# Stage borders of a block-attention, local-attention and feed-forward kernel: common stops replaced by waits for last readers

### Which function is being tuned?

```python
def layernorm(x): return (x - mean(x)) / sqrt(var(x) + 1e-5)      # over the last axis

def L0_attn(x, W_qkv, W_out, b_out):          # blocks of 128 rows, one head of 1024
    q, k, v = split(x @ W_qkv, 3)
    p = softmax_causal(blk(q) @ blk(k).T * 1024**-0.5)            # within a block
    return (p @ blk(v)) @ W_out.T + b_out

def layer(x, wqkv, qs, ks, wo, lg, lb, w1, b1, w2, b2):           # run twice
    q, k, v = split(shift_token(x) @ wqkv, 3)                      # 8 heads of 64
    q, k = rotary_xpos(l2norm(q) * qs, l2norm(k) * ks)
    x = x + local_attention(q, k, v, window=512) @ wo
    h = layernorm(shift_token(x)) * lg + lb
    a, g = split(h @ w1 + b1, 2)                                   # 2 * 2730 columns
    return x + (a * gelu(g)) @ w2 + b2

# x is (4, 8192, 1024) float32
x = x + L0_attn(layernorm(x), ...)
x = x + layer(layer(layernorm(x), ...), ...)
```

### Which lines change?

The wait on `left` goes from all stages. The tensors of the stages are laid out in another order, so that what a stage needs first lies over what the one before is done with first, and the first writer of a buffer waits for its last reader by name. At the end of each stage the plan gets steps of the next one: loads of transposed rows and rotary tables, constants, row fetches, norms and the eight transposes of the first feed-forward group. The second layer's wqkv gets SBUF of its own beside the stage's other tensors, w1 is split in four tensors, and w1, w2 and that wqkv are loaded in slices of 128 rows from GpSimd's queue instead of in few large transfers from ScalarE's.

```diff
@@ plan_attn
-        ring = [0]
+        ring = [1]
@@ side
+                if j == NB:
+                    seq += [one("consts"), one("fetch", 0, 0), one("fetch", 0, 1)]
+                if g == NG - 1:
+                    seq += [one("row", 0, i), one("fetch", *mlp_rows[i + 2])]
+                    seq += [one("w1", 1, kc) for kc in (2 * i, 2 * i + 1)]
...
-        for j in range(b_lo, b_lo + 2):
-            add("xload", j)
-        if li > 0:
-            add("wa")
-        for j in range(b_lo + 2, b_lo + 4):
-            add("xload", j)
-        add("x", b_lo)
+        if li == 1:
+            add("x", b_lo)
...
+        for kc in range(8):
+            add("w1", 2, kc)
         for i in range(len(groups[last])):
-            for _ in out_p(last, i):
-                pass
+            if i < 2:
+                for c in range(4 * i, 4 * i + 4):
+                    add("turn", 0, c)
+            for nh in range(2):
+                add("p", last, i, nh, nh)
             add("st", last, i)
@@ plan_mlp
+        def weights():
+            for kc in range(8):
+                add("w1", 3, kc)
+                yield 1
+            for kc in range(NCH):
+                add("w2", kc)
+                yield 1
...
+                if li == 0 and pr == 21 and gi == len(groups) - 1:
+                    add("ahead")
+                    for kc in range(8):
+                        add("wa", kc)
...
-            weave(paced(both(gi), pieces if gi > 0 else iter(()), 7), 43 + len(groups[gi]) * 6, side, 4400.0)
+            main = paced(both(gi), pieces, 7) if gi > 0 else paced(both(gi), weights(), 1)
+            weave(main, 43 + len(groups[gi]) * 6, side, 4400.0)
@@ sync_block
-    e.drain().then_inc(*K.left.up("block", "sync"))
+        elif name == "ahead":
+            e.wait_ge(*K.t_q(NG - 1, 7))
+            e.wait_ge(*K.sg[3]("xf"))
+            for j in range(4):
+                sync_xload(K, e, 0, 0, j)
+            e.wait_ge(*K.t_s(NG - 1))
+            e.dma_start(out=K.A[0].qsk[:], in_=K.qsk_in[0]).then_inc(*K.c[2].up("qsk", 0, by=16))
+            for j in range(4):
+                sync_table(K, e, 0, 0, j)
@@ gpsimd_block
+        elif name == "ahead":
+            e.wait_ge(*K.c[2]("qsk", 0))
+            for j in range(3):
+                gpsimd_x(K, e, 0, 0, j)
@@ sync_attn, step "r"
+            if j == b_lo:
+                for k in range(NB - 4, NB):
+                    if li == 0:
+                        e.wait_ge(*K.st[k % 4]("x1", k))
...
+                if li == 1:
+                    load_wo(K, e, 1)
@@ tensor_attn
-    e.wait_ge(K.left.sem, 5 * (1 + 2 * li))
-    e.wait_ge(*K.wa[0](li))
+    e.wait_ge(*(K.wa[2](1, 7) if li else K.wa[0](0)))
@@ new
+def load_w1(K, e, li, part, kc):
+    M = K.M[li]
+    lo, w = W1CUT[part] * 256, w1_width(part)
+    if kc == 0:
+        e.wait_ge(*narrow_end(K, "w1", li, part))
+        if part == 1:
+            e.wait_ge(*K.t_z("v", li, NB - 1))
+        if part == 2:
+            e.wait_ge(*K.t_sc(li, NG - 1, 3))
+        if part == 3:
+            e.wait_ge(*K.t_av(li, NG - 1, 3, 1))
+    e.dma_start(out=M.w1[part][:, kc * w:(kc + 1) * w], in_=K.sw1[li][kc * 128:(kc + 1) * 128, lo:lo + w]).then_inc(
+        *K.w[part].up("w1", li, kc, by=16))
+
+def tensor_turn(K, e, li, b_lo, gi, c):
+    M = K.M[li]
+    tb = M.TB[c % 2]
+    if gi == 0 and c == 0:
+        e.wait_ge(*K.v_o(li, NG - 1, 3, 1))
+        e.wait_ge(*K.v_p(li, NB - 4, 1))
+    elif c == 0:
+        e.wait_ge(*K.v_h(li, gi - 1, 6))
+    for i in range(len(mlp_groups(b_lo)[gi])):
+        m = e.transpose(tb[:, i * 128:(i + 1) * 128], M.hb[i][:, c * 128:(c + 1) * 128], K.ident[:])
...
@@ sync_mlp
+        elif name == "ahead":
+            e.wait_ge(*K.t_up(0, len(groups) - 1, 21, 0))
+            e.wait_ge(*K.sg[3]("m"))
+            for j in range(4, 8):
+                sync_xload(K, e, 1, 4, j)
...
@@ scalar_mlp
-        if name == "weights":
...
-            for k in range(2):
-                e.wait_ge(*narrow_end(K, "w2", li, k))
-                e.dma_start(out=M.w2[:].rearrange("p (g n) -> p g n", g=NCH)[:, k * 11:(k + 1) * 11, :],
-                            in_=K.sw2[li][k * 1408:(k + 1) * 1408, :].rearrange("(g p) n -> p g n", p=128)).then_inc(
-                    *K.w[4 + k].up("w2", li, by=16))
@@ gpsimd_mlp
+        elif name == "w1":
+            load_w1(K, e, li, *a)
+        elif name == "w2":
+            kc = a[0]
+            if kc == 0:
+                for j in range(NB - 4, NB):
+                    e.wait_ge(*K.st[j % 4]("o", li, j))
+            if kc in (0, 11):
+                e.wait_ge(*narrow_end(K, "w2", li, kc // 11))
+            e.dma_start(out=M.w2[:, kc * 1024:(kc + 1) * 1024], in_=K.sw2[li][kc * 128:(kc + 1) * 128, :]).then_inc(
+                *K.w[4 + kc // 11].up("w2", li, kc, by=16))
+        elif name == "wa":
+            kc = a[0]
+            if kc == 0:
+                e.wait_ge(*narrow_end(K, "qkv", 1, 0))
+                e.wait_ge(*K.v_g(0, len(groups) - 1, 21))
+            e.dma_start(out=K.A[1].wqkv[:, kc * 1536:(kc + 1) * 1536],
+                        in_=K.sqkv[1][kc * 128:(kc + 1) * 128, :]).then_inc(*K.wa[2].up(1, kc, by=16))
```

More of the change, by code:

```diff
@@ L205, in plan_attn @@
         ga = 1
-        ring = [0]
+        ring = [1]
         back = [iter(())]
+        mlp_rows = [(gi, i) for gi, gr in enumerate(mlp_groups(OWN_B if li else 4)) for i in range(len(gr))]
         whole = set()
@@ L241, in slot @@
                 yield from one("n", j - 1)
-            if j + 1 < NB:
+            if j + 1 < NB and (li == 1 or j >= 2):
                 yield from one("x", j + 1)
@@ L428, in __init__ @@
     def __init__(self, k, sb, ps):
+        self.UP = [ps(f"p_up{i}", [128, 512]) for i in range(2)]
         self.QP = [ps(f"p_qp{i}", [128, 512]) for i in range(2)]
+        self.YP = [ps(f"p_yp{i}", [128, 512]) for i in range(2)]
         self.SC = ps("p_sc", [128, 512])
         self.TB = ps("p_tb", [128, 1024], BF16)
[L432 to L435, removed]
+        self.wm = sb("p_wm", [128, 8 * 1024], BF16)
+        self.xhT = [sb(f"p_xhT{i}", [128, 8 * 512], BF16) for i in range(2)]
+        self.xh = [sb(f"p_xh{i}", [128, D], BF16) for i in range(8)]
+        self.qT = sb("p_qT", [128, 8 * 512], BF16)
+        self.boutr = sb("p_boutr", [128, D])
+        self.pb, self.pT = sb("p_pb", [128, 512], BF16), sb("p_pT", [128, 512], BF16)
+        self.mcaus = sb("p_mcaus", [128, 128], BF16)
+        self.uT, self.wvo = sb("p_uT", [128, 8 * 512], BF16), sb("p_wvo", [128, 8 * 1024], BF16)
         self.tk, self.to = k.wA[:, 0:8192], k.wA[:, 8192:16384]
@@ L455, in __init__ @@
         pfx = f"a{li}_"
+        self.SC = [ps(pfx + f"sc{i}", [128, 1024]) for i in range(2)]
         self.PR = [ps(pfx + f"pr{i}", [128, 512]) for i in range(3)]
-        self.SC = [ps(pfx + f"sc{i}", [128, 1024]) for i in range(2)]
         self.AV = ps(pfx + "av", [128, 512])
[L459 to L462, removed]
@@ L463, in __init__ @@
-        self.xT = [sb(pfx + f"xT{i}", [128, D], BF16) for i in range(8)]
+        if li == 0:
+            self.wqkv, self.wo = k.wA[:, 0:12288], k.wA[:, 12288:16384]
+            self.xT = [sb(pfx + f"xT{i}", [128, D], BF16) for i in range(8)]
+        else:
+            self.wqkv = sb(pfx + "wqkv", [128, 12288], BF16)
+            self.xT = [k.wA[:, i * D:(i + 1) * D] for i in range(8)]
         self.tabr = [sb(pfx + f"tr{i}", [128, 256]) for i in range(8)]
         self.tabm = [sb(pfx + f"tm{i}", [128, 256]) for i in range(3)]
-        self.kT = [sb(pfx + f"kT{i}", [128, 4 * 512], BF16) for i in range(3)]
@@ L467, in __init__ @@
-        self.qT = [sb(pfx + f"qT{i}", [128, 4 * 512], BF16) for i in range(2)]
-        self.vw = [sb(pfx + f"vw{i}", [128, 4 * 8 * 66], BF16) for i in range(4)]
[L469 to L473, removed]
+        self.qsk = sb(pfx + "qsk", [128, 256])
@@ new lines, in __init__ @@
+        self.sq = [sb(pfx + f"sq{i}", [128, D]) for i in range(2)]
+        if li == 0:
+            self.t1 = [sb(pfx + f"t1{i}", [128, D]) for i in range(2)]
+            self.t2 = [sb(pfx + f"t2{i}", [128, D]) for i in range(2)]
+        else:
+            self.t1 = [k.wA[:, 8192 + i * 2048:10240 + i * 2048].bitcast(F32) for i in range(2)]
+            self.t2 = [k.wA[:, 12288 + i * 2048:14336 + i * 2048].bitcast(F32) for i in range(2)]
+        self.qn = [sb(pfx + f"qn{i}", [128, D], BF16) for i in range(3)]
@@ new lines, in __init__ @@
+        self.nr = [sb(pfx + f"nr{i}", [128, 32]) for i in range(2)]
+        if li == 1:
+            self.kT = [sb(pfx + f"kT{i}", [128, 4 * 512], BF16) for i in range(3)]
+            self.qT = [sb(pfx + f"qT{i}", [128, 4 * 512], BF16) for i in range(2)]
+        self.mul, self.nb = sb(pfx + "mul", [128, 256], BF16), sb(pfx + "nb", [128, 8])
+        self.vw = [sb(pfx + f"vw{i}", [128, 4 * 8 * 66], BF16) for i in range(4)]
+        if li == 0:
```

(159 more changed lines are left out.)

216 lines of the change are left out of this document (61 added, 155 removed).

### What does the profiler show before the change?

How to read it: one execution, slowest core, us unless ns; L and a number is a source line. 1 busy time by engine, 2 the same in 40 slices (tenths; PEclk the granted TensorE clock), 3 DMA queues, 4 the chain that set the end, 5 groups by cost and what they waited for, 6 DMA issues and landing times.

```text
span 3575.1 us, 46815 instructions; the slowest of 8 cores (3540.7 to 3575.1 us)
## 1 busy us (share of the span) xinstructions
PE 3155.7 (88%) x18442; PEld 1513.6 (42%) x18442; DVE 1520.5 (43%) x2715; ACT 863.2 (24%) x1324; POOL 1092.9 (31%) x988
## 2 busy tenths in 40 slices
PE   5877886778965999999999968888499999999999
PEld 2433442334423444444444533444244444444446
DVE  2556654768852222322232227888332223222222
ACT  1111111546641111111111115666211111111111
POOL 4355546434411122212212115444021222212212
PEclk9989897889987999999999989999699999999999
DMA  9766659777766343343423245767642221212202
GB/s 186 149 158 177 167 156 173 110 158 164 182 171 217 80 103 92 84 100 91 100 73 78 71 111 110 153 158 184 195 174 77 74 86 65 77 70 78 83 30 83
DMA packets 343597, 433.53 MB, mean 121 GB/s; under 512 B 208850, under 2 KB 243922, under 8 KB 342354
## 3 DMA queue, kind: packets, MB, share of 16 engines
q1 hardware_dynamic: 291138, 327.23, 32.6%
q0 software_dynamic: 38736, 70.27, 12.9%
q10 hardware_dynamic: 13504, 33.03, 2.8%
HBM read 303.30 MB, written 173.02 MB: 133 GB/s over the span
## 4 chain that ended last, share of the span: by engine, by line
PE 73%; DVE 10%; DMA 4%; SPq 3%; ACT 3%; issue 3%; ACTq 2%; POOL 2%; POOLq 0%; DVEq 0%
PE m_pu L1483 35%; PE m_pd L1498 18%; PE a_pr L1157 5%; PE p_qp L786 4%; PE p_yp L840 3%; DVE a_pT L1279 2%; PE a_pr L1223 2%; PE a_av L1206 1%; ACTq L1590 1%; ACT a_pT L1348 1%; DMA wA<-WkT 1%; PE p_yp L770 1%; DVE p_den L895 1%; PE a_sc L1179 1%; DVE a_nr L1268 1%
## 5 line engine op out<-in xcount | busy, mean ns | idle before, releaser
L1483 PE MATMUL m_pu<-wA,m_w1b 128*128 128x512 bf16 (+3 forms) x4752 | 978.6, 367 | 0.0
L1483 PEld LDWEIGHTS m_pu<-wA,m_w1b 128*128 128x128 bf16 x4752 | 463.3, 98 | 495.3
L1603 ACT ACTIVATE wA<-m_pu,m_b1c 128x512 bf16<-128x512 f32 (+3 forms) x378 | 250.7, 664 | 1612.3 <-PE m_pu L1483 1612.2
L1157 PE MATMUL a_pr<-wA,a_xT 128*128 128x512 bf16 x1744 | 446.5, 399 | 74.2 <-DMA a_xT<-xlb 30.2
L1498 PE MATMUL m_pd<-m_w,m_h 128*128 128x512 bf16 x2208 | 506.0, 379 | 0.0
L1557 DVE SCALAR_TENSOR_TENSOR m_h<-m_pu,m_b1c,wA 128x512 bf16<-128x512 f32 (+3 forms) x288 | 207.7, 721 | 653.5 <-ACT wA L1603 653.4
L1348 ACT ACTIVATE a_pT<-a_sc,a_nb 128x1024 bf16<-128x1024 f32 (+1 forms) x344 | 362.1, 1102 | 167.7 <-PE a_sc L1179 166.6
L1498 PEld LDWEIGHTS m_pd<-m_w,m_h 128*128 128x128 bf16 x2208 | 213.6, 98 | 246.3
L1620 POOL TENSOR_TENSOR m_rs<-m_rs,mhalf 128x1 f32<-128x1 f32 x69 | 39.4, 571 | 907.2 <-DVE m_rs L1539 907.2
L1483 PE MATMUL m_pu<-wA,w1a 128*128 128x512 bf16 (+3 forms) x1440 | 302.3, 372 | 8.7 <-DVE m_h L1557 7.0
L1279 DVE TENSOR_TENSOR a_pT<-a_pT,a_mul 128x256 bf16<-128x256 bf16 (+1 forms) x476 | 251.8, 566 | 112.2 <-ACT a_pT L1348 111.9
(11 more groups left out here) (115 smaller groups left out, 2908.7 us busy)
## 6 DMA issues: line engine op xcount, KB each, us to landing
xfsp<-p_xf SPq DMA_DIRECT2D x39, 512.0 KB, 3.0
a_xr<-xfsp SPq DMA_DIRECT2D x35, 512.0 KB, 5.2
xasp<-a_xr SPq DMA_DIRECT2D x35, 512.0 KB, 3.7
m_xr<-xasp SPq DMA_DIRECT2D x35, 512.0 KB, 5.7
xlsp<-m_xr SPq DMA_DIRECT2D x35, 512.0 KB, 3.4
a_xr<-xlsp SPq DMA_DIRECT2D x35, 512.0 KB, 5.3
xbsp<-a_xr SPq DMA_DIRECT2D x35, 512.0 KB, 3.7
m_xa<-xasp SPq DMA_DIRECT2D x34, 512.0 KB, 5.5
```

Source lines behind the costliest of these rows:

```text
L1157: m = e.matmul(Z[:, :], T[:, kc * 128:(kc + 1) * 128], A.wqkv[:, kc * 1536 + s * 512:kc * 1536 + s * 512 + 512], start=kc == 0, stop=kc == 7)
L1483: m = e.matmul(M.PU[at][:, lo:w], M.w1_cols(kc, pr * 256 + part * 128), M.hT[gi % 2][:, kc * 512 + lo:kc * 512 + w], start=kc == 0, stop=k ...
L1603: e.activation(ge[:, lo:w], M.PU[at + 1][:, lo:w], AF.Gelu, bias=M.b1c[:, 2 * pr + 1:2 * pr + 2])._wait_ge(*K.t_up(li, gi, pr, 1)).then_in ...
```

### What were the times without the change?

| | before |
|---|---|
| time, median of 3 runs | 3582.03 us (3581.82 to 3740.11) |
| the profiled execution: its own time, span | 3576.64 us, 3575.1 us |
| spans of the eight cores | 3540.7 to 3575.1 us |
| granted clock of the profiled core, mean | 0.947 |
| TensorE busy | 3155.7 us (88%) |
| VectorE, ScalarE, GpSimd busy | 1520.5, 863.2, 1092.9 us |
| share of the last-ending chain on TensorE | 73% |
| TensorE's last product of the first attention stage ends, its next transpose starts | 1060.3 us, 1085.9 us |
| the last down product of the first feed-forward ends, the second attention starts | 2097.2 us, 2127.4 us |

### What was expected?

The prediction took TensorE to bound the kernel almost everywhere, but to idle at the four stage borders (140 us). Gains of 72 + 25 + 15 + 3 = 115 us, against some 8 us of contention, gave 3475 us, range 3440 to 3525 us.

### Did it help?

Faster: a run takes 2.3% less time than it did.

The changed kernel takes 3500.57 us against 3583.86 us, a ratio of 0.9773 (95% interval 0.9759 to 0.9787), so 2.3% or some 83 us less. In what follows, gains of single experiments are differences of such ratios times 3583.86 us. Executions whose time was well above the others, with a lower granted clock on one die, are left out of the ratios, but not of the medians.

The account below looks back on a forecast made before the run.

Parts of the forecast that it names:

- Which side of 2%: Whole kernel: chances 0.82 faster by over 2%, 0.13 within 2%, 0.05 slower by over 2%.
- Feed-forward borders: Before both feed-forward stages: nearly all TensorE waits for normalised rows and first gate should go, 72 of 83 us.
- 8 us of contention: Set against the gains: weight pieces issued by GpSimd beside the last attention group, and its block-stage wait for tables.
- Second attention's border: Before the second attention stage: weights come during the last down products, gaining 25 of 30 us.
- First attention's border: Before the first attention stage: only about 15 of 27 us, as starting earlier moves TensorE into waiting for GpSimd.
- the forecast's reading: First attention's opening is not TensorE's: it is busy 24.7 of 40 us, GpSimd 24.0 us, DMA engines at 0.86.
- Granted clock: First up products: shorter pauses raise the clock, about 1.7 us a feed-forward border, 3 in all.
- The other side: Every border: GpSimd, issuing w1 and w2 slices in order, blocks and stalls TensorE longer than the stop, giving 3620 us.

### Why the prediction came out as it did

The main cause of the gain is that TensorE no longer stands idle at the four borders between the stages, where it had waited 140 us on the profiled core for transposed rows, norms and a gate. With the second layer's row fetches, norms and transposes put back behind its attention, and all else as changed, the time rose by 19 us to 3516.39 us, and the stretch up to this layer's up products went from 452.0 to 469.7 us, where the kernel before has 467.4 us. The main cause of its being 83 us and not the forecast 107 us is new contention: w1 slices issued beside the last DMA transposes of each attention stage. With those slices held back until the transposes had landed the kernel took 3471.67 us, 24 us less by the ratios.

- **Which side of 2%, and where the waits are:** right, though by little: 2.3% less. Forecast were 3475 us in a range of 3440 to 3525 us, measured 3500.57 us. The waits for normalised rows and for the first transposed rows are gone after. That the time still lies in the range is in part luck: the feed-forward borders fell short by 27 us and the second attention's by 9 us, while the first attention's came out 6 us better.
- **Feed-forward borders, forecast 72 of 83 us and 3 us from the clock, less 8 us of contention: this is the step that failed.** Up to the end of their first 80 up products the two borders bring 20.7 and 19.3 us, 40.0 us together (means of the eight cores). The mechanism of the loss had been named, weight pieces from GpSimd beside the last attention group, but its size was off by more than three times. It was 27.1 us (14.1 and 13.0 us, the run with the slices held back), because the last transposes of the attention output landed after 23.7 us and not 4.2 us, and the output projection waits for exactly these. With this mended the two borders bring 67.0 us of the 75. TensorE still waits 10 us for each last transpose, where it waited 2 to 5 us before. Part of that is the sync queue, where the last row fetch stands ahead of the transposes and waits for a norm. In the first layer there is also a wait for the group before the last, 12.8 us on the mean of the cores (3.5 us before), which stays at 12.1 us with the slices held back. GpSimd issued no slice in the 25 us before it on the profiled core, but row fetches of the next stage, 1.5 MB in all, and two stores stand just ahead of these transposes in the sync queue; that they are the cause was not tried.
- **Second attention's border, forecast 25 of 30 us:** too high. Its wait was 28.8 us on the mean of the cores, and 15.6 us were gained. The weights were in time, as forecast; the step that failed is that nothing was set against the residual rows of the stage before. In its last down products TensorE waited 11.2 us on the mean (18.4 us on the profiled core) for such a row, since its load stood behind four transposes in the sync queue. With these loads put ahead of the transposes the kernel took 3483.1 us, 13 us less by the ratios, and the stretch from the first up product to the second attention fell from 991.4 to 978.0 us, 36 us below the kernel before (7.3 us of them from its first 80 up products).
- **First attention's border, forecast 15 of 27 us:** right in kind, some 6 us low. Its projections start 27.1 us earlier and its first scores 20.6 us earlier, because the opening takes 66.9 us and not 60.4 us. In the forecast's reading GpSimd limits it, which was not tried; GpSimd is busy 48.65 us of the first 65.1 us after the change, and the DMA share that the profile gives for them is 1.07.
- **Granted clock, forecast 3 us:** right in kind, half the size. The first 80 up products took 17.43 us in the second layer after the change and 19.3 us before (8.77 and 10.53 us), and 13.23 and 16.9 us (7.05 and 9.88 us) in the first layer, 5.6 us together. In the 40 us before those of the second layer TensorE had been busy for 5.57 us, and the granted clock was 0.54, so mostly at its lower level of 1.2 GHz.
- **The other side**, GpSimd stalling every border for longer than the stop: did not happen. What came of it is the weaker form above.

The Trainium skill, DMA: Bandwidth & Descriptors, section Queues, rings and completion order, says that each DMA engine takes turns between the queue rows that have work for it, a packet at a time. The turns themselves are not seen here, but the traces agree in kind: with fourteen slices on GpSimd's queue the sync queue's transposes landed after 23.7 us, with twelve of these behind them after 7.8 us, and in the kernel before after 4.2 us. The DMA share was 0.89 in the 36 us of the border. The same page, section Rules for kernel authors, says that a transpose next to ordinary DMAs needs nothing; that is about keeping transposes of two queues apart for right results, and here the transposes next to slices cost 27 us of time.

### What carries over to other kernels?

When a stop between stages is taken out, list which transfers are the last that the old stage's chain depends on, and try issuing the next stage's bulk loads behind them: here early loads beside short transposes on the critical chain cost 27 us. An in-order queue turns every step put ahead into a wait for all behind it, so loads that the present stage still needs (here the residual rows, 13 us) go before those for the next. A border's idle time is an upper bound; what is moved into the stage before has to be placed against that stage's own tail.

### What did the hardware show that was not expected?

- The issue of a DMA transpose of the attention output took 1.2 us on the sync queue before, at a DMA share of 0.84 (1049 to 1058 us), with only that queue's own row transfers beside it. With weight slices on GpSimd's queue as well, the last two took 9.6 and 9.9 us (share 0.94 from 1035 to 1062 us), and everything behind them in the sync queue waited. Four transposes from DRAM took 21.5 us to issue beside the eight slices of wqkv.
- The delay does not follow the number of slices: 14 just ahead and among the transposes gave 23.7 us to landing, 10 gave 18.8 us, eight issued just ahead 9.0 us, two 7.8 us, none 4.2 us (medians of the last three transposes on one core, first layer, the eight in the second). From core to core the medians of the first layer differ too: 20.0 to 24.8 us with 14, 16.4 to 20.1 us with 10.
- With its waits gone, the first feed-forward took exactly 978.0 us on all eight cores, though the stages before it had started it up to 25 us apart.
